# A field-interaction kernel with the quarter as inner partition index, a 512-wide offset-16 part and one split half-tile instead of three

**Profile.** One profiled execution on the slowest core, in us unless ns is written; L12 is line 12 of the kernel. 1 busy time (PEld: TensorE's weight loads), 2 busy tenths in 40 slices (PEclk: granted clock), 3 DMA queues, 4 the chain that ended last, 5 costly groups with the idle time before them and its releaser, 6 DMA issues.

```text
span 618.0 us, 6218 instructions
## 1 busy us (share of the span) xinstructions
PE 572.2 (93%) x1904; PEld 322.1 (52%) x1904; DVE 531.0 (86%) x300; ACT 290.3 (47%) x244; POOL 225.7 (37%) x135
## 2 busy tenths in 40 slices
PE   0066999999999999999999999999999999999998
PEld 0033555556555555555555555555555555555457
DVE  0426999999999999999999999999999999999620
ACT  0024637272645536373727355462737273644321
POOL 5774888877453718182634445000000000000000
PEclk9997999999999999999999999999999999999996
DMA  6879794949495976959495949678694939315000
GB/s 202 177 167 211 161 205 120 208 117 203 106 210 118 194 154 146 202 118 203 107 204 113 206 95 199 146 170 169 132 201 107 206 81 205 71 33 104 0 0 1
DMA packets 39584, 89.22 MB, mean 144 GB/s; under 512 B 9584, under 2 KB 20208, under 8 KB 39568
## 3 DMA queue, kind: packets, MB, share of 16 engines
q1 hardware_dynamic: 32816, 83.98, 64.2%
q0 software_dynamic: 4096, 2.11, 2.1%
q10 hardware_dynamic: 2656, 2.94, 1.6%
HBM read 84.79 MB, written 4.20 MB: 144 GB/s over the span
## 4 chain that ended last, share of the span: by engine, by line
PE 66%; DVE 11%; issue 8%; ACT 7%; DMA 3%; POOL 2%; SPq 2%; DVEq 0%; ACTq 0%
PE z_ps L709 37%; PE z_ps L718 21%; DVE raw L624 5%; DVE prod L571 5%; ACT part_hi L415 3%; ACT hid L429 3%; POOL gathered L287 2%; PE z_ps L745 2%; DMA gathered<-in_table,rows_sb 1%; DMA xq<-x_fields 1%; PE z_ps L825 1%; SPq L343 1%; PE q_ps L758 1%; PE z0b_ps L835 1%; SPq L337 1%
## 5 line engine op out<-in xcount | busy, mean ns | idle before, releaser
L709 PE MATMUL z_ps<-prod,w_sb 128*128 128x512 f32 x752 | 339.3, 597 | 34.8 <-DVE prod L571 34.5
L709 PEld LDWEIGHTS z_ps<-prod,w_sb 128*128 128x128 f32 x752 | 141.8, 191 | 193.8 <-issue 182.8
L287 POOL DMA_INDIRECT gathered<-in_table,rows_now x96 | 185.0, 1927 | 123.4 <-DMA x_fields<-gathered 94.0
L415 ACT ACTIVATE part_hi<-raw 128x1536 fp32r<-128x1536 f32 (+1 forms) x64 | 115.7, 1808 | 79.1 <-DVE raw L624 78.7
L649 DVE TENSOR_TENSOR part_lo<-raw,part_hi 128x1536 fp32r<-128x1536 f32 (+1 forms) x64 | 137.8, 2153 | 12.1 <-ACT part_hi L415 11.1
L429 ACT ACTIVATE hid<-z_ps,bias_sb 32x1024 f32<-32x1024 f32 (+1 forms) x90 | 99.6, 1106 | 56.3 <-PE z_ps L745 55.1
L718 PE MATMUL z_ps<-part_hi,w_hi 128*128 128x512 f32 x240 | 99.0, 488 | 0.0
L571 DVE TENSOR_TENSOR prod<-x,xs_lo 128x2048 f32<-128x2048 f32 x32 | 72.0, 2284 | 22.3 <-DMA xs_lo<-x_fields 22.3
L718 PE MATMUL z_ps<-part_hi,w_lo 128*128 128x512 f32 x240 | 76.7, 395 | 0.0
L718 PE MATMUL z_ps<-part_lo,w_hi 128*128 128x512 f32 x240 | 76.7, 395 | 0.0
L624 DVE TENSOR_TENSOR raw<-hid,xs_hi 128x2048 f32<-128x2048 f32 x32 | 73.1, 2283 | 0.0
(11 more groups left out here) (69 smaller groups left out, 210.1 us busy)
## 6 DMA issues: line engine op xcount, KB each, us to landing
xs_hi<-x_fields SPq DMA_DIRECT2D x64, 512.0 KB, 8.8
xs_lo<-x_fields SPq DMA_DIRECT2D x56, 512.0 KB, 8.7
x<-x_fields SPq DMA_DIRECT2D x64, 128.0 KB, 2.7
x_fields<-gathered SPq DMA_DIRECT2D x32, 128.0 KB, 10.1
xs_lo<-x_fields SPq DMA_DIRECT2D x16, 256.0 KB, 7.2
xq<-x_fields SPq DMA_DIRECT2D x128, 32.0 KB, 9.8
gathered<-in_table,rows_now POOLq DMA_INDIRECT x96, 7.5
w_sb<-in_w ACTq DMA_DIRECT2D x1, 512.0 KB, 4.7
```

Of the source, the lines that this page charges most:

```text
L287: pool.indirect_dma_start(out=gathered[:, k, i, :], out_offset=None, in_=table, in_offset=bass.IndirectOffsetOnAxis(ap=rows[:, i:i + 1], a ...
L415: nc.scalar.activation(flat(part_hi, i % SRING, i), flat(raw, i % RAWS, i), ACT.Copy).then_inc(s_part_hi, 1)
L709: last = pe.matmul(out[:, half, :], weights[j], prod[:, at, j, HC * half:HC * half + HC], start=start and j == 0, stop=stop and j == 1)
```

**Old kernel.**

| | before |
|---|---|
| median of 3 runs (lowest to highest) | 618.7 us (618.12 to 619.89) |
| profiled execution: its own time | 619.77 us |
| profiled execution: span | 618.0 us |
| mean granted TensorE clock | 0.985 |
| PE busy | 572.2 us (93%) |
| DVE busy | 531.0 us (86%) |
| ACT busy | 290.3 us (47%) |
| POOL busy | 225.7 us (37%) |
| DMA moved | 89.22 MB in 39,584 packets, mean 144 GB/s |

**Task.**

```python
def _cin(x, Ws, bs):                      # x: samples x 32 fields x 32 values
    h = x
    for i, (W, b) in enumerate(zip(Ws, bs)):
        O, H = W.shape[0], h.shape[1]
        z = jnp.einsum('bhd,bmd,ohm->bod', h, x, W.reshape(O, H, F))
        z = jax.nn.relu(z + b[None, :, None])
        if i < n_layers - 1:
            h, direct = (z[:, :O // 2, :], z[:, O // 2:, :])
        else:
            direct = z
        directs.append(direct)
    return jnp.sum(jnp.concatenate(directs, axis=1), axis=-1)
...
z = _cin(e, (W0, W1, W2), (b0, b1, b2))   # 128, 128 and 1 outputs
h = relu(concat([z, dense_ctx]) @ W_top1 + b_top1)
y = relu(h @ W_top2 + b_top2) @ W_top3
```

**Change tried.** Partition p stood for quarter p // 32 and field p % 32; now it stands for field p // 4 and quarter p % 4. Each of the four loads of a tile therefore writes every fourth partition instead of 32 adjoining ones, and the rotated tiles of one partition lie side by side in DRAM (tile step C instead of 4 C). The scratch holds 80 rows a chunk instead of 64, by a third store. The offset-16 part is 512 columns wide with two 128 x 512 matmuls in place of eight 128 x 256 ones, and has its own loads `x16`. In the first split pair one half-tile is split and three stay fp32; their matmuls no longer wait for `part_lo`. The ids and first rows come in one load. At the start `xs_hi` of chunk 0 is loaded ahead of chunk 1's tiles, and the `xq` loads go last. The weights are laid out to match.

```diff
+HALVES = (1, 4, 4, 4)
+ROWS = 2 * F + F // 2
...
-    scratch = nc.dram_tensor("x_fields", (NCH, 2 * F, C), F32).ap()
+    scratch = nc.dram_tensor("x_fields", (NCH, ROWS, C), F32).ap()
...
-            return 3 if i == ODD else 4
+            return HALVES[i]
...
-                return bass.AP(row.tensor, row.offset, [[C, F], [G4 * C, tiles], [1, C]],
+                return bass.AP(row.tensor, row.offset, [[C, F], [C, tiles], [1, C]],
...
-                    sp.dma_start(x4[F * q:F * q + F, p, :], stored(c)[0:F, :]).then_inc(s_x4[p], 16)
+                    at = (F - G4 * q) % F
+                    sp.dma_start(x4[q:P:G4, p, :], stored(c)[at:at + F, :]).then_inc(s_x4[p], 16)
...
-                    sp.dma_start(xs_lo[F * q:F * q + F, p, lo:hi, :],
-                                 shifted(c, G4 * lo + q, hi - lo)).then_inc(loaded, 16)
+                    sp.dma_start(xs_lo[q:P:G4, p, lo:hi, :], shifted(c, lo, hi - lo)).then_inc(loaded, 16)
...
+            def load_x16(c):
+
                 for i in range(2):
...
+                    at = F // 2 * i
+                    sp.dma_start(x16[:, i, :], stored(c)[at:at + 2 * F, :].rearrange("r (j n) -> (r j) n", n=HC)
+                                 ).then_inc(s_x16, 16)
...
-            sp.dma_start(first_row_sb[:], first_row).then_inc(s_ids, 16)
             store(0, 0)
-            for c in range(2):
-                wait_stored(0, c)
-                load_x4(c, c)
-                load_lo(c, c, 0, 2, s_lo_pair0[c])
-                load_lo(c, c, 2, SLO, s_lo[c])
-                if c == 0:
-                    store(0, 1)
-                load_xq(c, c, F // 2, xq16, s_xq16)
-                load_xq(c, c, 0, xq, s_xq)
-            spread_hi(0, 0)
+            wait_stored(0, 0)
+            load_x4(0, 0)
+            load_lo(0, 0, 0, 2, s_lo_pair0[0])
+            load_lo(0, 0, 2, SLO, s_lo[0])
+            load_x16(0)
+            store(0, 1)
+            load_hi(0)
+            wait_stored(0, 1)
+            load_x4(1, 1)
+            load_lo(1, 1, 0, 2, s_lo_pair0[1])
+            load_lo(1, 1, 2, SLO, s_lo[1])
+            wait_apart(sp, s_p16, 1)
+            load_x16(1)
+            load_xq(0, 0)
+            load_xq(1, 1)
...
-                dve.tensor_tensor(prod16[:], xq[:, r % KC, :], xq16[:, s, :], ALU.mult).then_inc(s_p16, 1)
+                dve.tensor_tensor(prod16[:], x16[:, 0, :], x16[:, 1, :], ALU.mult).then_inc(s_p16, 1)
...
-                pe.wait_ge(s_part_lo, PAIRS1 * (KC * g + r) + i + 1)
+                n = PAIRS1 * (KC * g + r) + i
+                if i == ODD:
+
+                    pe.wait_ge(s_raw, n + 1)
+                    for at in range(halves(i), 4):
+                        product(at // 2, at % 2, w1_odd[:, at // 2, :], raw, i % RAWS)
+                pe.wait_ge(s_part_lo, n + 1)
...
-                if i == ODD:
-                    last = product(1, 1, w1_odd[:], raw, i % RAWS)
...
-                for w in (w16_hi, w16_lo):
-                    for j in range(4):
-                        last = pe.matmul(z0_banks(g, r)[:, j // 2, Q4 * (j % 2):Q4 * (j % 2) + Q4], w[:, j, :],
-                                         parts16[:], start=False, stop=w is w16_lo and j % 2 == 1)
+                for j in range(2):
+                    last = pe.matmul(z0_banks(g, r)[:, j, :], w16_parts[:, j, :], parts16[:], start=False, stop=True)
```

More of the change, by code:

```diff
@@ L38, with build @@
 PAIRS = PAIRS0 + PAIRS1
+HALVES = (1, 4, 4, 4)
 ODD = 0
 XQR = 4
-def build(nc, table, ids, first_row, dense_t, w0a, w0b, w16, w1, w2, bias_cin, b2, wt1a, wt1z, wt1d, bt1,
+ROWS = 2 * F + F // 2
+def build(nc, table, ids, dense_t, w0a, w0b, w16, w1, w2, bias_cin, b2, wt1a, wt1z, wt1d, bt1,
           wt2, bt2, wt3, ones_in, mask_in, signs_in, y_out):
-    scratch = nc.dram_tensor("x_fields", (NCH, 2 * F, C), F32).ap()
+    scratch = nc.dram_tensor("x_fields", (NCH, ROWS, C), F32).ap()
     with ExitStack() as ctx:
@@ L72, in sem @@
             return ctx.enter_context(nc.semaphore(name))
-        ids_sb = sb("ids_sb", [P, NCH, NBQ], I32)
-        first_row_sb = sb("first_row_sb", [P, 1], I32)
+        ids_sb = sb("ids_sb", [P, NCH * NBQ + 1], I32)
         rows_sb = sb("rows_sb", [P, NCH, NBQ], I32)
@@ L88, in build @@
         xq = sb("xq", [P, XQR, Q4])
-        xq16 = sb("xq16", [P, 2, Q4])
+        x16 = sb("x16", [P, 2, HC])
         hid = sb("hid", [P, 2, 2, C])
@@ L95, in build @@
         part_lo = sb("part_lo", [P, SRING, 2, C], F32R)
-        prod16 = sb("prod16", [P, Q4])
-        round16 = sb("round16", [P, Q4], F32R)
-        parts16 = sb("parts16", [P, Q4], F32R)
+        prod16 = sb("prod16", [P, HC])
+        round16 = sb("round16", [P, HC], F32R)
+        parts16 = sb("parts16", [P, HC], F32R)
         direct = sb("direct", [P, 2, C])
@@ L119, in build @@
         w16_rest = sb("w16_rest", [P, O])
-        w16_hi = sb("w16_hi", [P, G4, O], F32R)
-        w16_lo = sb("w16_lo", [P, G4, O], F32R)
-        signs = sb("signs", [P, 1 + 2 * G4])
+        w16_signed = sb("w16_signed", [P, 2, O])
+        w16_parts = sb("w16_parts", [P, 2, O], F32R)
+        signs = sb("signs", [P, 1 + 2 * 2 + 1])
         w1_sb = sb("w1_sb", [P, NS, O])
@@ L126, in build @@
         w1_lo = sb("w1_lo", [P, NS, O], F32R)
-        w1_odd = sb("w1_odd", [P, O])
+        w1_odd = sb("w1_odd", [P, 2, O])
         w1b_sb = hid[:, 0, 0, :].rearrange("p (t o) -> p t o", o=O)
@@ L153, in build @@
                  (bias_sb[:], bias_cin), (w1_sb[:], w1[:, 0, :, :]), (w1b_sb, w1[:, 1, :, :]),
-                 (w1_odd[:], w1[:, 1, 2 * ODD + 1, :]), (w2_sb[:], w2), (b2_sb[:], b2),
+                 (w1_odd[:], w1[:, 1, 2 * ODD:2 * ODD + 2, :]), (w2_sb[:], w2), (b2_sb[:], b2),
                  (ones[:], ones_in), (mask[:], mask_in), (dense[:], dense_t),
@@ L168, in build @@
         s_hi = sem("hi_loaded")
-        s_xq16 = [sem(f"xq16_loaded{i}") for i in range(2)]
+        s_x16 = sem("x16_loaded")
         s_xq = [sem(f"xq_loaded{i}") for i in range(XQR)]
@@ L301, in _ @@
                 for k in range(KC):
-                    wait_apart(pool, s_store[k % 2], 32 * ((KC // 2) * (g - 1) + k // 2 + 1))
+                    wait_apart(pool, s_store[k % 2], 48 * ((KC // 2) * (g - 1) + k // 2 + 1))
                     gather(g, k, rows_now[:, k, :])
@@ L310, in shifted, with stored @@
                 row = scratch[bass.ds(c, 1), at:at + 1, 0:1]
-                return bass.AP(row.tensor, row.offset, [[C, F], [G4 * C, tiles], [1, C]],
+                return bass.AP(row.tensor, row.offset, [[C, F], [C, tiles], [1, C]],
                                runtime_checks=row.runtime_checks)
+            def stored(c):
+                return scratch[bass.ds(c, 1), :, :].rearrange("a m n -> (a m) n")
             def store(g, k):
@@ L317, in store @@
                 wait_apart(sp, s_gather[k], 16 * NBQ * (g + 1))
-                for i in range(2):
-                    sp.dma_start(stored(c)[F * i:F * i + F, :].rearrange("l (q n) -> (l q) n", n=Q4),
-                                 gathered[:, k, :, :].rearrange("p i d -> p (i d)")).then_inc(s_store[k % 2], 16)
+                for at, n in ((0, F), (F, F), (2 * F, ROWS - 2 * F)):
+                    sp.dma_start(stored(c)[at:at + n, :].rearrange("l (q n) -> (l q) n", n=Q4),
+                                 gathered[0:G4 * n, k, :, :].rearrange("p i d -> p (i d)")).then_inc(s_store[k % 2], 16)
@@ L322, in wait_stored @@
             def wait_stored(g, k):
-                wait_apart(sp, s_store[k % 2], 32 * ((KC // 2) * g + k // 2 + 1))
-            def stored(c):
-                return scratch[bass.ds(c, 1), :, :].rearrange("a m n -> (a m) n")
+                wait_apart(sp, s_store[k % 2], 48 * ((KC // 2) * g + k // 2 + 1))
             def load_x4(c, p):
                 for q in range(G4):
-                    sp.dma_start(x4[F * q:F * q + F, p, :], stored(c)[0:F, :]).then_inc(s_x4[p], 16)
+                    at = (F - G4 * q) % F
+                    sp.dma_start(x4[q:P:G4, p, :], stored(c)[at:at + F, :]).then_inc(s_x4[p], 16)
@@ L334, in load_lo @@
             def load_lo(c, p, lo, hi, loaded):
                 for q in range(G4):
-                    sp.dma_start(xs_lo[F * q:F * q + F, p, lo:hi, :],
-                                 shifted(c, G4 * lo + q, hi - lo)).then_inc(loaded, 16)
-            def load_xq(c, k, shift, to, loaded):
-                for j in range(4):
-                    sp.dma_start(to[F * j:F * j + F, k, :],
-                                 stored(c)[shift:shift + F, Q4 * j:Q4 * j + Q4]).then_inc(loaded[k], 16)
+                    sp.dma_start(xs_lo[q:P:G4, p, lo:hi, :], shifted(c, lo, hi - lo)).then_inc(loaded, 16)
@@ new lines, in load_x16, with load_xq, load_hi @@
+            def load_x16(c):
+                for i in range(2):
+                    at = F // 2 * i
+                    sp.dma_start(x16[:, i, :], stored(c)[at:at + 2 * F, :].rearrange("r (j n) -> (r j) n", n=HC)
```

(91 more changed lines are left out.)

**Estimate beforehand.** TensorE and VectorE nearly full in the steady part, both waiting for chunk 1's loads at the start. 618.7 - 2.5 (TensorE work) - 2 (stalls) - 4 (start) = 610.2 us, range 604 to 618.

**Outcome.** The edit saved 1.7% of the run time.

The changed kernel takes 607.7 us (median of 4 runs, 606.9 to 608.9) against 618.4 us before: ratio 0.9825, 95% interval 0.980 to 0.985. The profiled execution took 608.86 us, its span 607.0 us.

A forecast was written before the change was run, and what follows sets the result against it.

The forecast's parts named there:

- Steady part: Over 16 stages, TensorE gains some 2.5 us from less matmul work and another 2 us from fewer small stalls.
- half of its small stalls: Steady part: VectorE sheds 0.5 us a stage, which takes away about half of TensorE's small stalls, 2 us.
- set them off against each other on VectorE: Steady stage: VectorE sheds two thirds of the 1.75 us subtraction, pays about half back in wider offset-16 work: 0.5 us.
- Start: Loads of chunk 1: longer runs over partitions of the whole memory raise the rate, taken as likelier; 4 us gained.
- the early `xs_hi`: Start: 2 MB ahead of chunk 1's loads cost 10 us at 202 GB/s, about 4 in a gap: 5 to 6 later.
- the first step of the term: Start: if the load rate rises by half, chunk 1 starts some 3 us earlier.
- the forecast's faster case: Start, rate up by half: chunk 1 some 3 us earlier, its second pair and offset-16 part another 2.
- The forecast's way to the other side: Start: rate stays at 202 GB/s, 6 us lost against 4.5 gained, 620.5 us; chance of slower 0.11.
- Spread or long runs?: Loads: each spreads over partitions of the whole memory in longer runs, so the rate may rise by half from 202 GB/s.

**Why the prediction came out right in total, and where its steps were off.**

The forecast was 610.2 us in a range of 604 to 618; the kernel took 607.7. The main causes are two. The loads into every fourth partition run at 383 GB/s instead of 202, and the start and the first stage, which wait for them, are 5.5 us shorter; the wider offset-16 part together with the lighter first split pair take 5.5 us from 13 steady stages. Both terms of the forecast were too small, and a part of the one for the start came out by luck.

**Steady part: 4.5 us forecast, 5.5 us measured.** The forecast gave TensorE 0.16 us less work a stage (0.48 us from two 512-wide matmuls in place of eight 256-wide ones, less 0.31 us for two more fp32 half-tiles), 2.5 us over 16 stages, and 2 us for half of its small stalls. In a stage whose chain is matmuls alone, work fell from 33.70 to 33.46 us, 0.24 us: the two terms came as sized (0.95 to 0.46 us, 2.95 to 3.28), and split pairs that the change leaves as they were take 2.76 instead of 2.80 us each. They take 2.76 too where the old layout or the old half-tiles are put back into the whole change, and 2.80 where the layout or the half-tiles are changed alone; so neither of these shortens them, and which other part of the change does was not found. Over 13 stages that is 3.1 us. The other 2.4 us are what is left over: they lie in the stages in which TensorE waited, one of which fell from 33.25 to 32.72 us. Of this the trace shows half as waits: from 95 to 520 us TensorE waited 1.2 us for VectorE's products before, and not at all after.

**What the forecast did not say is that the two edits need each other.** It set them off against each other on VectorE, 0.5 us a stage, but its sum books the extra half-tiles as 0.31 us of cost a stage and the wider offset-16 part as 0.48 us of gain. On the chip 13 stages take 438.2 us before, 438.9 with the half-tiles changed alone, 441.2 with the rest of the change but the half-tiles as before, and 432.65 with both. Busy time from 95 to 520 us in the kernel before:

```profile
95.00:520.00 425.00, 423.46 (x1423) 238.95 (x1423) 411.85 (x223) 225.56 (x181) 158.58 (x83) 1.00 0.75 158
```

The wider part takes time from TensorE and gives it to VectorE (its product and the step that makes `parts16` take 0.68 and 0.74 us a chunk where they took 0.43 and 0.48), which was at 411.9 of 425 us already; without the lighter split VectorE sets the pace (415.7 of 425 us), and TensorE idles 9.0 of 425 us. The lighter split without the wider part leaves TensorE full with more to do. With both, TensorE has less to do and VectorE keeps up with it. The wider part was not run alone: that it is what makes the 441.2 us is argued from the layout alone leaving the 13 stages at 438.2. Nor were the parts of the half-tile edit run apart (VectorE's subtraction, ScalarE's split, the wait that the fp32 matmuls no longer have).

**Start: 4 us forecast, 5.5 us measured; this term was mis-sized.** That the rate would rise and outweigh the early `xs_hi` was right. With the old layout put back into the whole change, chunk 1's loads ran at 203 GB/s instead of 383, its first product started 10.5 us later, and the kernel took 621.3 us. Yet the first step of the term, chunk 1 some 3 us earlier, came out by luck. The forecast put the rate up by half, and it rose by 90%; even so chunk 1's first product started only 2.45 us earlier (45.64 against 48.09 us), since 2 MB of `xs_hi` come first. An estimate from the two measured starts, 56.16 us at 203 GB/s and 45.64 at 383, in proportion to the time per byte, puts it at 48.8 us for a rate up by half: 0.7 us later than before, and not 3 earlier. Chunk 1's offset-16 matmuls came 3.0 us earlier, where the forecast's faster case had 5, of which it counted 4.

The part that was missed is the first stage, 2.5 us shorter. VectorE starts layer 1 of chunk 0 5 us earlier (51.46 against 56.45 us), and TensorE, which idled 1.9 of 35 us from 60 to 95 us, idles no more. Busy time there before, and in the next fence after:

```profile
60.00:95.00 35.00, 33.12 (x102) 18.44 (x102) 34.09 (x19) 17.76 (x15) 30.43 (x16) 1.00 0.86 182
```

```profile
60.00:95.00 35.00, 35.00 (x102) 18.99 (x101) 34.02 (x19) 18.97 (x16) 30.43 (x16) 1.00 0.54 171
```

With the layout alone changed the first stage shortened by 2.2 us, and with the half-tiles alone by 1.2 us; so the layout suffices for most of it, and the two do not add up.

**The early `xs_hi`** was priced at 10 us at the old rate, of which 4 were to fall into a gap, so that chunk 1 would come 5 to 6 us later. That was too little: with the old layout in the whole change chunk 1's first product starts 8.1 us later than before (56.16 against 48.09). At the new rate it is cheap: the start is 1.4 us later than with the layout alone changed, everything else of the change included. The forecast's way to the other side, 620.5 us (its own terms give 620.2), lies near the 621.3 measured with the old layout, but by terms that offset each other: against the kernel before, the trace loses 7.4 us by chunk 1's offset-16 matmuls and 1.3 in the tail, and gains 1.2 in the first stage and 5.6 in the steady part.

**Spread or long runs?** The forecast named both as the reason for a faster rate. Only the spread matters by more than a few per cent: with adjoining partitions and long runs 213 GB/s and 620.9 us, with every fourth partition and 4 KB runs 384 GB/s and 609.1 us. The Trainium skill (SBUF — State Buffer, "Door 1: The DMA port swizzle") states that the rate goes by the ports that the partitions reach, and gives about 218 GB/s as the asymptote for the 8 ports of 32 adjoining partitions. The 202 to 213 GB/s measured from 42 to 46 us agree; the stretches of 4 us beside it, which hold other transfers too, show up to 225.

**What to carry to other kernels.**

When a load writes a quarter of the partitions, let it write every fourth one rather than 32 adjoining ones; here that turned 202 GB/s into 383, and a shorter run left it at 384. What faster loads are worth is read from the stage that waits for them: the steady stages, with DMA at 0.79 of its time, gained nothing from the rate. And where two engines are both nearly full, price an edit on both of them: here the edit that moved work back to TensorE was worth nothing alone, the rest of the change without it made the steady part 3 us longer, and together they took 5.5 us off.

**What the runs showed of the hardware beyond that.**

The tail after the last offset-16 matmuls took 85.5 us before, 85.6 after and 83.3 with the layout alone changed, with the same tower code behind it. The granted clock differs there: in the last 8 us it was 0.50 before and after, the 1.2 GHz level, and 0.61 with the layout alone changed, between the two levels on average. That this makes the whole 2.2 us is not shown. The early wait for chunk 1 shows both levels: in the changed kernel the granted clock was 0.50 from 46 to 50 us, where TensorE had been idle from about 40 to 48 us, and 1.00 from 52 to 56 us, with TensorE busy from 48 us on.

Loads into every fourth partition take the sync queue longer to issue: eight loads of `xs_lo` for chunk 1 before, and in the next fence after (start us, us, queue, line).

```profile
39.84 3.72 SPq L337 DMA_DIRECT2D xs_lo<-x_fields  x8
```

```profile
37.44 5.06 SPq L339 DMA_DIRECT2D xs_lo<-x_fields  x8
```

That is 0.47 us a load against 0.63. It goes with the partitions too: the eight took 3.67 us with adjoining partitions and long runs, and 5.16 with every fourth partition and 4 KB runs.

A plain 128 x 512 fp32r matmul took 0.230 us in some of these kernels and 0.233 us in others at the full granted clock, for the same operation; the cause stays open.
